# First-half norms on VectorE with sums in PSUM, expert picks from the logits, and new engine orders in a one-core decoder block

## What was changed

The change has four parts.

1. The norms of quarters 0 and 1 after the self attention and after the cross attention. VectorE writes the sum back into its PSUM bank in place of `z`, takes the statistics from there, and scales from there too, in new steps xnorm and mnorm. GpSimd no longer makes the offset for these, and ScalarE no longer has their norm. The bank's next writer waits for x1 or x2 in place of the sum. Quarters 2 and 3 are as before.
2. The pick works on the logits less their maximum: the best are those equal to zero. So it does not begin with the exponential, which ScalarE now writes to a tile of its own, `pexp`; VectorE sums it in the midst of the pick. GpSimd multiplies it by the reciprocal of the sum, adds the two picks' masks, and multiplies both into `cw` (new step pick).
3. The halving of the shared expert goes into its second product. `hid_ready` now counts GpSimd's products alone.
4. All four tables of steps are changed.

The diff, with "..." for what is left out; of the tables only the lines of PE_STEPS around cwT1:

```diff
         PE_STEPS = steps("""
...
-            mix3 gate_up7 next2 gate_up8 lg2 cwr6 down3 down4 next3 down5 lg3 cwr7 down6 cwr8 gate_up9 gate_up10 down7
-            cwT1 down8 gate_up11 cwr10 down9 gate_up12 cwr11 down10 gate_up13 cwr12 down11 gate_up14 cwr13 gate_up15
+            down2 mix3 cwr4 gate_up7 down3 cwr5 next2 gate_up8 cwr6 next3 down4 cwr7 lg2 lg3 down5 cwr8 gate_up9 down6
+            gate_up10 down7 down8 cwT1 gate_up11 down9 cwr10 gate_up12 cwr11 gate_up13 cwr12 down10 gate_up14 cwr13
...
+        OFFSETS = [s for s in NORMS if s in ACT_STEPS]
+        def by_dve(stage, q):
+            return (stage, q) not in OFFSETS
...
-            def power(n, q):
+            def power(n, q, offset):
...
-                if n < Q or n >= 4 * Q - 2:
+                if not offset:
                     return
...
+                elif stage == "pick":
+                    mine = slice(n * GN, (n + 1) * GN)
+                    pool.wait_ge(sum_ready, n + 1)
+                    nc.gpsimd.tensor_tensor(cw[:, mine], pexp[:, mine], ..., ALU.mult).then_inc(share_ready, 1)
+                    pool.wait_ge(picked, n + 1)
+                    nc.gpsimd.tensor_tensor(s1[:, mine], s1[:, mine], s2[:, mine], ALU.add).then_inc(both_ready, 1)
+                    pool.wait_ge(share_ready, n + 1)
+                    pool.wait_ge(both_ready, n + 1)
+                    nc.gpsimd.tensor_tensor(cw[:, mine], s1[:, mine], cw[:, mine], ALU.mult).then_inc(cw_ready, 1)
...
+            def summed(q):
+                return ps[:, mid(q), 0:QN * D].rearrange("p (b c) -> p b c", b=QN)
...
-                    last = nc.vector.bn_stats(st[:, b, :], src[:, b, :])
+                    last = nc.vector.bn_stats(st[:, b, :], src[:, b, :] if src is not None else summed(q)[:, b - q * QN, :])
...
-                    last = nc.vector.tensor_scalar(dst[:, b, :], src[:, b, :], mv[:, b, 0:1], rstd[:, b:b + 1],
+                    x_b = src[:, b, :] if src is not None else summed(q)[:, b - q * QN, :]
+                    last = nc.vector.tensor_scalar(dst[:, b, :], x_b, mv[:, b, 0:1], rstd[:, b:b + 1],
                                                    ALU.subtract, ALU.mult)
...
             def pick(g):
-                dve.wait_ge(pr_ready, g + 1)
...
+                dve.wait_ge(lg_ready, g + 1)
+                link(nc.vector.scalar_tensor_tensor(out=key_g, in0=l_g, scalar=0.0, in1=tie_g, op0=ALU.is_equal,
+                                                    op1=ALU.mult))
                 link(nc.vector.tensor_reduce(scalar_of(7, g), key_g, AX, ALU.max))
                 link(nc.vector.tensor_tensor(s1_g, key_g, spread(7, g), ALU.is_equal))
+                link(nc.vector.scalar_tensor_tensor(out=s2_g, in0=s1_g, scalar=-BIG, in1=l_g, op0=ALU.mult, op1=ALU.add))
+                dve.wait_ge(pr_ready, g + 1)
+                nc.vector.tensor_reduce(scalar_of(4, g), group(pexp, g), AX, ALU.add)
                 link(nc.vector.tensor_reduce(scalar_of(8, g), s2_g, AX, ALU.max))
+                nc.vector.reciprocal(scalar_of(6, g), scalar_of(4, g)).then_inc(sum_ready, 1)
                 link(nc.vector.tensor_tensor(key_g, s2_g, spread(8, g), ALU.is_equal))
                 link(nc.vector.tensor_tensor(key_g, key_g, tie_g, ALU.mult))
                 link(nc.vector.tensor_reduce(scalar_of(9, g), key_g, AX, ALU.max))
-                link(nc.vector.tensor_tensor(s2_g, key_g, spread(9, g), ALU.is_equal))
-                link(nc.vector.tensor_tensor(s1_g, s1_g, s2_g, ALU.add))
-                nc.vector.tensor_tensor(cw_g, s1_g, cw_g, ALU.mult).then_inc(cw_ready, 1)
+                nc.vector.tensor_tensor(s2_g, key_g, spread(9, g), ALU.is_equal).then_inc(picked, 1)
...
             def hidden(k):
...
+                if routed(k):
+                    nc.vector.tensor_tensor(gu[:, m, :], ga[:, m, :], up, ALU.mult).then_inc(gu_ready, 1)
+                    return
...
-                    nc.vector.tensor_scalar(hh[:, m, :], gu[:, m, :], 0.5, None, ALU.mult).then_inc(hid_ready, 1)
+                nc.vector.scalar_tensor_tensor(out=hh[:, m, :], in0=ga[:, m, :], scalar=0.5, in1=up, op0=ALU.mult,
+                                               op1=ALU.mult).then_inc(gu_ready, 1)
...
+                elif stage == "xnorm":
+                    scaled(norm_no("attn", n), n, x1, None, x1_ready)
+                elif stage == "mnorm":
+                    scaled(norm_no("mix", n), n, x2, None, x2_ready)
```

More of the change, by code:

```diff
@@ L264, in decoder_block @@
[L264 to L273 removed]
+            pv2 scores13 ctxT0 pv3 shift11 shift12 attn0 ctxT1 scores14 attn1 shift13 scores15 norm0 warm2 cross0
@@ L274, in decoder_block @@
         DVE_STEPS = steps("""
             scores0 scores1 scores2 query1 scores3 scores4 scores5 scores6 scores7 scores8 value0 chain8 scores9
-            value1 chain9 scores10 pv0 chain10 scores11 pv1 scores12 pv2 chain11 scores13 pv3 chain12 chain13 attn0
-            attn1 scores14 scores15 chain14 cross0 chain15 cross1 mix0 mix1 pv4 pv5 pv6 pv7 router0 pick0 hidden0
-            attn2 attn3 hidden1 hidden2 cwT0 cross2 hidden3 hidden4 cross3 mix2 hidden5 hidden6 mix3 hidden7 hidden8
-            router1 pick1 hidden9 cwT1 hidden10 y0 hidden11 y1 hidden12 hidden13 hidden14 hidden15 hidden16 hidden17
@@ L280, in decoder_block @@
-            y2 y3 final2 final3""")
+            value1 chain9 scores10 pv0 chain10 scores11 pv1 scores12 pv2 chain11 chain12 pv3 scores13 attn0 chain13
+            scores14 attn1 xnorm0 scores15 chain14 cross0 xnorm1 chain15 cross1 mix0 mix1 mnorm0 pv4 pv5 mnorm1 pv6
+            pv7 router0 pick0 hidden0 attn2 attn3 hidden1 hidden2 cwT0 hidden3 cross2 hidden4 cross3 mix2 hidden5 mix3
+            hidden6 hidden7 hidden8 router1 pick1 hidden9 hidden10 cwT1 y0 hidden11 y1 hidden12 hidden13 hidden14
@@ L281, in decoder_block @@
+            hidden15 hidden16 hidden17 y2 y3 final2 final3""")
         POOL_STEPS = steps("""
-            shift0 shift1 shift2 bias0 shift3 shift4 shift5 shift6 shift7 shift8 pv0 shift9 pv1 shift10 pv2 pv3 shift11
-            attn0 attn1 shift12 shift13 shift14 shift15 mix0 mix1 pv4 rest0 pv5 pv6 rest1 pv7 attn2 attn3 hidden1
-            hidden2 hidden3 mix2 hidden4 hidden5 mix3 rest2 hidden6 rest3 hidden7 hidden8 hidden10 y0 hidden11 y1
-            hidden12 hidden13 hidden14 hidden15 hidden16 hidden17 y2 y3""")
+            shift0 shift1 bias0 shift2 shift3 shift4 shift5 shift6 shift7 shift8 pv0 shift9 pv1 shift10 pv2 pv3
@@ L288, in decoder_block @@
+            shift11 attn0 shift12 attn1 shift13 shift14 shift15 mix0 mix1 pv4 rest0 pv5 pv6 rest1 pv7 pick0 attn2
+            attn3 hidden1 hidden2 mix2 hidden3 mix3 hidden4 hidden5 rest2 rest3 hidden6 hidden7 hidden8 pick1 y0
+            hidden10 hidden11 y1 hidden12 hidden13 hidden14 hidden15 hidden16 hidden17 y2 y3""")
         NORMS = [s for s in DVE_STEPS if s[0] in ("attn", "mix", "y")]
+        OFFSETS = [s for s in NORMS if s in ACT_STEPS]
         def norm_no(stage, q):
             return Q + NORMS.index((stage, q))
+        def by_dve(stage, q):
+            return (stage, q) not in OFFSETS
@@ L411, in _ @@
             for q in range(Q):
[L412 removed]
+                power(q, q, False)
             pool.wait_ge(act_warm, 1)
```

98 lines of the change are left out of this document (46 added, 52 removed).

## The program it belongs to

```python
# self attention, 16 heads of 8, relative positions
xn = (x - mu) * rsqrt(var + 1e-05) * ln_gamma + ln_beta
content_score = einsum('bthd,bshd->bhts', q + u_bias, k)
pos_score = _rel_shift(einsum('bthd,phd->bhtp', q + v_bias, p))
attn = softmax((content_score + pos_score) / sqrt(dh))
x = layernorm(x + (attn @ v) @ Wout.T + bout)
# cross attention on 77 context rows
x = layernorm(x + softmax(x @ ctx.T) @ ctx)
# 16 experts, the two best of each token, and a shared one
shared = silu(xf @ Sg) * (xf @ Su) @ Sd
topk_p, topk_i = top_k(softmax(xf @ Wr), 2)
routed = sum over e of (silu(xf @ Wg[e]) * (xf @ Wu[e]) @ Wd[e]) * cw[:, e]
x = layernorm(x + routed + shared)
```

## Where the time went without the edit

| | us |
| --- | --- |
| median of 3 runs | 157.29 |
| the runs | 157.00, 157.29, 158.66 |
| the profiled execution | 157.81 |
| its span | 156.0 |
| busy: TensorE, VectorE, GpSimd, ScalarE | 139.5, 117.5, 99.0, 95.3 |

### Its profile

The page is one execution under the profiler, slowest core; times in us unless marked ns, Lnnn a source line. Parts: engine busy times, 40 slices in busy tenths (PEclk is TensorE's granted clock), DMA queues, the critical chain, the costliest instruction groups (busy, mean ns, idle before and its releaser), DMA issues.

```text
span 156.0 us, 5101 instructions
## 1 busy us (share of the span) xinstructions
PE 139.5 (89%) x2079; PEld 105.5 (68%) x2079; DVE 117.5 (75%) x343; ACT 95.3 (61%) x192; POOL 99.0 (63%) x117
## 2 busy tenths in 40 slices
PE   6998999999999888897998998699999979999940
PEld 2543677687899887794757775467788866766930
DVE  6969499899999978987358689855982999865262
ACT  3677557879989856689955241766674424674300
POOL 8876995199785776199698402426875605956532
PEclk9999999999999999999999999999999999999995
DMA  4670223100336400000005000000000000100001
GB/s 154 168 286 0 54 70 90 36 0 4 89 86 179 105 7 6 4 4 2 4 0 186 4 0 4 0 0 0 2 4 0 2 0 0 38 34 0 0 0 67
DMA packets 5465, 6.59 MB, mean 42 GB/s; under 512 B 1051, under 2 KB 4611, under 8 KB 5315
## 3 DMA queue, kind: packets, MB, share of 16 engines
q1 hardware_dynamic: 4867, 5.75, 12.9%
q10 hardware_dynamic: 576, 0.53, 1.1%
HBM read 3.79 MB, written 0.52 MB: 28 GB/s over the span
## 4 chain that ended last, share of the span: by engine, by line
PE 49%; DVE 25%; ACT 11%; POOL 7%; issue 5%; POOLq 0%; DVEq 0%; ACTq 0%
PE ps L887 47%; DVE pm L732 6%; POOL pl L447 4%; ACT moe_c L562 2%; ACT ph L566 2%; DVE pm L739 2%; PE ps L995 2%; DVE nmx L751 2%; ACT q_c L512 1%; DVE q_c L698 1%; DVE nm L754 1%; ACT q_c L492 1%; DVE xh L769 1%; DVE st L656 1%; DVE nm L758 1%
## 5 line engine op out<-in xcount | busy, mean ns | idle before, releaser
L447 POOL TENSOR_TENSOR pl<-moe_c,ph 128x1024 f16<-128x1024 f32 x16 | 34.0, 2130 | 13.6 <-ACT ph L566 13.5
L456 POOL TENSOR_TENSOR ph<-ph 128x512 f32<-128x512 f32 x16 | 20.6, 1289 | 19.7 <-PE ps L887 10.4
L887 PE MATMUL ps<-qd,kp 128*128 128x32 f16 (+1 forms) x768 | 25.0, 193 | 1.0 <-issue 0.3
L887 PEld LDWEIGHTS ps<-qd,kp 128*128 128x128 f16 x768 | 23.7, 98 | 3.2 <-issue 1.7
L732 DVE TRANSPOSE_TENSOR_REDUCE pm<-ps 128x32 f32<-128x1024 f32 x16 | 20.0, 1249 | 4.2 <-PE ps L887 3.9
L887 PE MATMUL ps<-moe_c,ph 128*128 128x128 f32 x144 | 19.6, 283 | 0.2 <-POOL ph L456 0.2
L887 PEld LDWEIGHTS ps<-moe_c,ph 128*128 128x128 f32 x144 | 17.4, 191 | 2.7 <-issue 2.4
L562 ACT ACTIVATE moe_c<-ps 128x1024 f32<-128x1024 f32 x16 | 16.5, 1032 | 2.6 <-PE ps L887 2.6
L887 PEld LDWEIGHTS ps<-i,nm 128*128 128x128 bf16 x512 | 14.6, 96 | 3.2 <-DVE nm L758 1.9
L566 ACT ACTIVATE ph<-ps 128x1024 f16<-128x1024 f32 x16 | 16.5, 1030 | 0.0
L887 PE MATMUL ps<-i,nm 128*128 128x32 bf16 x512 | 15.6, 176 | 0.7 <-issue 0.5
(11 more groups left out here) (134 smaller groups left out, 272.4 us busy)
## 6 DMA issues: line engine op xcount, KB each, us to landing
qd<-q_dn SPq DMA_DIRECT2D x28, 64.0 KB, 2.5
ph<-in_w_ffn SPq DMA_DIRECT2D x1, 1152.0 KB, 5.0
moe_c<-in_w_down SPq DMA_DIRECT2D x1, 576.0 KB, 5.0
x_sb<-in_x SPq DMA_DIRECT2D x2, 256.0 KB, 3.1
out<-pl SPq DMA_DIRECT2D x4, 128.0 KB, 1.8
wp<-in_w_proj ACTq DMA_DIRECT2D x1, 320.0 KB, 4.5
kp_c<-in_ctx_t SPq DMA_DIRECT2D x1, 308.0 KB
cn<-in_ctx_n SPq DMA_DIRECT2D x1, 308.0 KB
```

The source lines that it names most:

```text
L447: nc.gpsimd.tensor_tensor(lo, p32[:, u % 2, :].rearrange("p (n i) -> p n i", i=CI), hi, ALU.subtract).then_inc(p_lo, 1)
L456: nc.gpsimd.tensor_tensor(hh[:, k % 3, :], gu[:, k % 3, :], cwr[:, k % 3, :], ALU.mult).then_inc(hid_ready, 1)
L887: return nc.tensor.matmul(o, w, r, start=start, stop=stop, skip_group_check=True)
```

## On the chip

The kernel now needs 3.1% less time.

| | before | after |
| --- | --- | --- |
| median of 4 runs, us | 157.44 | 152.79 |
| the runs | 157.00, 157.29, 157.59, 158.66 | 152.39, 152.72, 152.86, 152.93 |
| the profiled execution, its span | 157.81, 156.0 | 152.93, 151.1 |

The ratio is 0.969, with a 95% interval from 0.963 to 0.975. The forecast was 154.5, from 153.0 to 156.8. On two later occasions the same kernel had medians of 154.35 and 153.95 (ratios 0.978 and 0.977); the experiments show a part of the reason.

What follows compares the result with a forecast made beforehand. TensorE was taken to bound the experts' stage, where only its gaps can be won, and VectorE to set the pace from 22 to 50 us. 0.8 - 0.5 - 3.05 = -2.75 us gave 155.06 for the profile, 154.5 median, range 153.0 to 156.8.

Steps and rivals of the forecast that it cites:

- The early scores: Stretch up to pv0: scores2 now directly behind job14 and job15, shift0 behind job17; charged 0.8 us slower.
- lands 2.7 us later, at 23.57: Second spread-query pair's last transfer, issued at 20.87; scores2 needs it, so TensorE would stand from 22.65 to 23.6.
- The middle: First half's norms moved to VectorE, pv0 to gate_up0: first gate_up 0.5 us earlier, between 1.0 gain and 0.9 loss.
- The experts: From gate_up0 to the last down: gains 0.36 + 1.80 + 1.09 less 0.2, so 3.05 us faster.
- The three gaps: TensorE's waits in the experts' stage before 94.03, 99.07 and 126.20: 0.36, 1.80 and 1.09 us, all to be won.
- the hold at pick1: VectorE and GpSimd excluding each other there: three holds of 1.1 us, 3.3 against 1.64 in today's wait; 0.2 charged.
- the 1.80: TensorE's gap at norm2, waiting for ScalarE's norm of attn2; gate_up3 placed before it was to fill all 1.80 us.
- 0.7 us are in hand: At gate_up3: hidden1's first product done near 96.2, TensorE through gate_up2, down0 and cwT0 at 96.9.
- The gaps: Rival, experts' stage: half of the 1.80 us at norm2 and 1.0 at cwT1 return; 156.4 us, chance 0.18.
- The hold: Rival: VectorE and GpSimd block each other for all three products at pick1, 1.4 us more; 155.9 us, chance 0.08.
- The norms at their upper bound: Slower rival, middle stage: norms in PSUM cost 0.96 us each, 3.84 for four, on VectorE; 158.3 us, chance 0.07.
- third rival: The early wait before scores2 does not spread, as the transfer lands earlier or VectorE catches up; 153.7 us, chance 0.11.

Runs made afterwards that it cites:

- after_again: The changed kernel run again without edits, for a second profile; median 154.35 us over 6 runs.
- halving_back: The changed kernel with the shared expert's halving as its own VectorE operation again; gate_up0 to the last down 58.08 us, against 57.47.
- early_late: The changed kernel with two extra 64 KB transfers ahead of the second query pair's last transfer; median 154.53 us over 6 runs.
- norms_act: The changed kernel with only the first half's four norms back on ScalarE, orders as changed; pv0 to gate_up0 40.15 us, against 36.04.
- mid_back: The changed kernel with the whole middle of the kernel before, norms and orders from unit 8 to next1; pv0 to gate_up0 37.13 us.

## Looking back

### Why the prediction was wrong in size

It had the direction and the largest term, and missed each of the three by 0.5 to 1.0 us to the same side.

- **The early scores, +0.8 forecast, -0.2 measured.** The step that failed is "lands 2.7 us later, at 23.57": one landing was taken for the program's. In the profile after it landed at 22.6, in time. It is late (8.5 to 8.8 us after the first spread transfer's issue) in four of the six profiles with the old early order, both of the kernel before's among them, and in three of the ten with the new one, and 7.1 to 7.7 us after in the others. The rest of the step held: in after_again the wait was 1.22 us, it spread to pv0 in full, and VectorE's wait was 1.64. The prediction named an earlier landing, by half a microsecond in the sum and with a chance of 0.11 as a rival, but not as something that changes from execution to execution. So it is in part luck that the result lies below the range: the later medians, 154.35 and 153.95, lie inside it and near the forecast, and that too is luck, as there a late landing or a late start made up for what the other two terms missed.
- **The middle, -0.5 forecast, -1.0 measured.** The step was right in its parts: the norm pair at 0.70 us, statistics from PSUM at no extra, x2 earlier. The sum was made against a profile in which TensorE paused twice for 0.72 us; the prediction gave no place to them. Without pauses the change is worth about 0.4 us here, so the term was right and the other 0.6 are chance.
- **The experts, -3.05 forecast, -3.75 measured.** The three gaps (3.25 us) all went. The 0.2 charged for the hold at pick1 was not due: the hold came, 1.4 us of it, but 0.7 us were left (the sum had put 1.5 in hand, with a hold of 1.64). The last down's wait, 0.19 us for GpSimd before, went too and was not in the sum: 3.44. The last 0.3 is that a gap's row is not all a wait costs: where nothing waits, the next matmul starts before the row's end. gate_up2 started 0.36 us after attn3's end before and starts 0.24 ahead of it now (91.42 + 1.13 = 92.55 against 92.31). That is in TensorE's busy time, 57.40 against 57.05 us.
- **The reason for the 1.80.** "0.7 us are in hand" at gate_up3 was wrong: hidden1's product came as reckoned (95.13; 96.2 less the 1.14 by which gate_up0 is earlier is 95.06), but TensorE was there 0.6 earlier than reckoned, for the same overlap. It just went well: halving_back, 0.43 us more on VectorE, already waits.
- **The rivals.** The gaps did not come back, though with nothing in hand that was nearer than its chance. The hold took two operations and not three. The norms at their upper bound did not happen: 0.70 us for the pair, 0.40 and 0.49 for sum and statistics. Of the third rival's two reasons the first, an earlier landing, is what the result's profile shows, and the second, that VectorE catches up, has fallen: early_late's wait reached the end. Its time, 153.7, was missed by 0.9 us, as the other two terms were larger as well.

### What to carry to other kernels

A transfer whose landing a reordering uncovers has to be read in several executions, since it may have been hidden only by what stood in front of it; where its landing moves by a microsecond, put other work in front of its reader. The price of a wait on TensorE is its idle time and the overlap that it breaks, some 0.1 to 0.25 us each here. A gap that has two causes, a late producer and a place in the queue, is won by either, so price the edits together, and undo them one by one to see which carries it. Before a longer stage is put down to an edit, read its granted clock: in norms_act and mid_back about 1.0 and 0.4 us came with a fall to half.
